# Two-batch transport attention with a routed expert layer: where the first batch's expert results are put back in token order

## Chip, cores and metric

One core of one Trainium2 chip (trn2). The metric is the device time of one execution in microseconds (us), lower is better. The hardware profiler's record of one execution gives the span and the rows quoted below.

## The reference, cut to what matters

```python
x = x + conv_ref(ln_c(x), W, b)      # a transport plan between 1024 pixels, times the values
t = to_tokens(x)                     # [2, 1024, 128]
t = t + ffn_ref(ln_t(t), Wg, bg, W1, b1, W2, b2)
x = from_tokens(t)

def ffn_ref(x, ...):                 # 8 experts, 2 per token
    xf = x.reshape(-1, D)
    top_w, top_i = top_k(xf @ Wg + bg, 2);  top_w = softmax(top_w)
    out = 0
    for e in range(8):
        h = gelu(xf @ W1[e] + b1[e])
        out += w_dense[:, e:e+1] * (h @ W2[e] + b2[e])

def conv_ref(x, W, b):
    q, k, v = ...                    # scaled products of the normed pixels
    u    = logm - logsumexp(q k^T, rows)
    vpot = logm - logsumexp(q k^T + u, columns)
    out  = exp(q k^T + u + vpot) v
```

The input x is 2 x 128 channels x 32 x 32 in fp32: two batches of 1024 tokens of 128 channels, and the hidden width is 512.

## The kernel before, in words

The five engines run programs written out by hand and meet at semaphores; each engine and each DMA queue takes its work in the order of its program. Batch 0's attention comes first, then batch 1's, then the expert tiles of both batches, then a tail.

**Attention of one batch.** A row stage takes eight tiles of 128 rows: TensorE makes the logits (L480), VectorE copies them out with the row minimum (`row_guard`, L914), ScalarE takes the exponentials with the row sum (`row_exps`, L729). ScalarE then takes the logarithms (`row_log`, L739, in two parts), VectorE makes the row terms (`row_logsumexp`, L921), TensorE spreads them (`spread_lse`, L511) and ScalarE copies them to `lse_bc` (`copy_lse`, L746). A column stage takes eight column tiles: transposes (`col_logits`, L504), `col_logit` (L930), `col_exps` (L752), `scale_v` (L937, L941), and the value product `plan_v` (L522), which sums all eight in PSUM. VectorE then adds the sum to x (L1138); its semaphore is `t_done`.

**Routing of one batch.** TensorE turns x into tokens (`route_tokens`, L538) and forms the gate logits (`route_gate`, L546). VectorE computes mean and variance, the two best experts and a slot for every (token, choice) pair (`route_stats` to `route_slots`, L960 to L1049). ScalarE writes the normed tokens (`route_norm`, L762). For batch 0 this is woven into the row stage of batch 1, with the second half of `route_norm` (tokens 0 to 3) one by one in the first four column steps (L802). For batch 1 it is woven into the first expert steps (`within`, L1163).

**Sorting tokens.** A batch's 2048 (token, choice) pairs are sorted by expert and padded to 23 tiles of 128 rows. GpSimd scatters the normed tokens into a DRAM scratch with 16 indirect DMAs a batch (L408). Batch 0's rows are 128 floats wide; batch 1's are 129, the last being the place in token order to which the result shall go, so VectorE makes a second copy of the normed tokens (`copy_normed`, L1161). The scratch of batch 0 is cleared with zeros by one DMA (L291), that of batch 1 is filled with pads from two buffers (L295); batch 0's column stage begins after both (`zero_filled`).

**Expert tiles.** SP loads tile g into one of ROWS = 8 buffers (L311). In step p TensorE runs `hidden(p)` (eight matmul instructions, L647), the transpose `tokens(p + 2)` (L567) and `outputs(p - 1)` (eight, L656); tiles 0 and 1 are transposed at L626, ahead of the last `plan_v` of batch 1. ScalarE copies the transposed tokens (L811) and takes the gelus (L818). VectorE copies the expert's first weights (L1080) and adds the second bias into the result buffer (`add_bias`, L1150), of which each batch has RING = 4.

**Results before.** ScalarE's queue stores the results of batch 0 tile by tile in sorted order (`store_y`, L822). When all 23 have landed (L424), GpSimd gathers them to token order with 16 indirect DMAs (`gather_y`, L421): two ahead, then one between every two scatters of batch 1's results, and four after the last of them. Batch 1's results are scattered straight to token order with 23 indirect DMAs (`scatter_y`, L416). A buffer is free when its scatter has landed; `add_bias` waits for that (L1148). From tile 31 on the load of tile g also waits for the scatter of tile g - 8, because that scatter reads its addresses from the tile's last column (L309).

**Tail.** SP waits for all scatters of batch 1 and loads them in four quarters (L316). ScalarE scales the first choice (`scale_first`, L855), VectorE adds the second (`combine`, L1207), TensorE turns a quarter back (`mix`, L635), VectorE adds it to x (`add_mixed`, L1155), SP stores it. The order of the eight quarters is `MIX_ORDER` (L245): three of batch 0, four of batch 1, the last of batch 0.

Of the kernel before, what the change touches and what calls it, by code (L numbers as in the profile page):

```python
# [13 lines left out]
P = 128  # L14
# [4 lines left out]
def metaformer_block(  # L19
# [27 lines left out]
    ROWS = 2 * RING  # L47
# [7 lines left out]
    with ExitStack() as ctx:  # L55
# [22 lines left out]
        zeros = sb("zeros", [P, C])  # L78
# [46 lines left out]
        xs_sb = sb("xs_sb", [P, ROWS, C + 1])  # L125
# [11 lines left out]
        xf_tok = [seeds[:, 0:N].rearrange("p (t c) -> p t c", c=C), xf_rows[:, 0, :, 0:C]]  # L137
        ys0_sb, ys1_sb = (xn[:, k, :].rearrange("p (r c) -> p r c", c=C) for k in range(2))
# [3 lines left out]
        y0_tok = negz[:, :, :].rearrange("p k (t c) -> p k t c", c=C)  # L142

        y1_quarters = lse_bc[:, :, :].rearrange("p b n -> p (b n)").rearrange("p (q r c) -> p q r c", q=QUARTERS, c=C)
        y1_tok = y1_quarters.rearrange("p q (k t) c -> p k q t c", k=TOP)
# [15 lines left out]
        conv_in, gate_in, zero_filled = sem("conv_in"), sem("gate_in"), sem("zero_filled")  # L161
# [3 lines left out]
        zeroed, zeros_set, consts_set, bias_set = sem("zeroed"), sem("zeros_set"), sem("consts_set"), sem("bias_set")  # L165
# [20 lines left out]
        y1_in = [sem(f"y1_in{q}") for q in range(QUARTERS)]  # L186
        xs_in = [sem(f"xs_in{r}") for r in range(ROWS)]
        ys0_out, ys1_out = ([sem(f"ys{b}_out{r}") for r in range(RING)] for b in range(B))
# [3 lines left out]
        y0_in = [sem(f"y0_in{i}") for i in range(NT)]  # L192
# [25 lines left out]
        SECOND = TB + 2  # L218
# [8 lines left out]
        def mix_bank(b, q):  # L227

            n = (mixed(b, q) - 1) % QUARTERS
            return (ps_a if n < 2 else ps_h)[:, n % 2, 0:N // QUARTERS]  # L230
# [4 lines left out]
        def y_of(b, k, i):  # L235

            return y0_tok[:, k, i, :] if b == 0 else y1_tok[:, k, i * QUARTERS // NT, i % (NT // QUARTERS), :]
# [6 lines left out]
        EARLY = QUARTERS - 1  # L244
        MIX_ORDER = [*((0, q) for q in range(EARLY)), *((1, q) for q in range(QUARTERS)), (0, EARLY)]  # L245

        def mixed(b, q):
            return MIX_ORDER.index((b, q)) + 1

# [34 lines left out]
        def _(sp):  # L284
            for u in range(N_X):
                sp.dma_start(x_sb[:, u // 2, cols(u % 2)], x[u // 2, :, cols(u % 2)]).then_inc(x_in[u], 16)
                if u == 1:
                    sp.dma_start(conv_wt_sb[:, :], conv_wt).then_inc(conv_in, 16)

            sp.wait_ge(zeros_set, 1)  # L290
            sp.dma_start(xs0_dram.rearrange("(g p) c -> p g c", p=P),  # L291
                         zeros[:, :].unsqueeze(1).to_broadcast([P, TB, C])).then_inc(zero_filled, 16)
            sp.wait_ge(pads_set, 2)
            for pad, (at, to) in zip(pads, PADS):
                sp.dma_start(xs1_dram[at * P:to * P, :].rearrange("(g p) c -> p g c", p=P), pad).then_inc(zero_filled, 16)  # L295
# [6 lines left out]

            for b in range(B):
                sp.wait_ge(scattered[b], 16 * TOP * NT)
                for g in range(b * TB, (b + 1) * TB):
                    if ROWS <= g < TB + ROWS:
                        sp.wait_ge(xs_tr, g - ROWS + 1)
                    elif g >= TB + ROWS:
                        sp.wait_ge(ys1_out[g % RING], 16 * ((g - ROWS - TB) // RING + 1))  # L309
                    tile_rows = slice((g - b * TB) * P, (g - b * TB + 1) * P)  # L310
                    sp.dma_start(xs_sb[:, g % ROWS, 0:C + b], (xs0_dram, xs1_dram)[b][tile_rows, :]).then_inc(xs_in[g % ROWS], 16)  # L311
            for r in range(RING):
                sp.wait_ge(ys1_out[r], 16 * len([g for g in range(TB, G) if g % RING == r]))
            for q in range(QUARTERS):
                rows = TOP * N // QUARTERS
                sp.dma_start(y1_quarters[:, q], ys1_dram[q * rows:(q + 1) * rows, :].rearrange("(k t p) c -> p (k t) c", k=TOP, p=P))\  # L316
                    .then_inc(y1_in[q], 16)

            sp.wait_ge(out_done, mixed(0, EARLY - 1))
            sp.dma_start(out[0, :, 0:EARLY * N // QUARTERS], x_sb[:, 0, 0:EARLY * N // QUARTERS]).then_inc(stored, 16)  # L320
            for b, q in MIX_ORDER[EARLY:]:
                sp.wait_ge(out_done, mixed(b, q))
                sp.dma_start(out[b, :, quarter(q)], x_sb[:, b, quarter(q)]).then_inc(stored, 16)
            sp.wait_ge(stored, 16 * (1 + len(MIX_ORDER[EARLY:])))

        @block.gpsimd
        def _(pool):
            pool.memset(mean_w[:, :], 1.0 / C).then_inc(norm_consts, 1)
            pool.memset(eps_col[:, :], EPS_C).then_inc(norm_consts, 1)
            pool.memset(zeros[:, :], 0.0).then_inc(zeros_set, 1)  # L330
# [54 lines left out]

            route_rstd()


            pool.wait_ge(zero_filled, 16 * 3)
            for b in range(B):  # L390
                if b == 1:
                    pool.wait_ge(scattered[0], 16 * TOP * NT)
                    for k in range(TOP):

                        quarter_rows = N // QUARTERS
                        pool.iota(xf_rows[:, k, :, C:C + 1].rearrange("p t o -> p (t o)").bitcast(I32),
                                  pattern=[[TOP * quarter_rows, QUARTERS], [P, NT // QUARTERS]], base=k * quarter_rows,
                                  channel_multiplier=1).then_inc(dst_set, 1)
                pool.wait_ge(slots_done, b + 1)
                if b == 1:  # L400
                    pool.wait_ge(dst_set, TOP)
                for n, i in enumerate((*range(NT // 2, NT), *range(NT // 2))):
                    if n % (NT // 2) == 0:

                        pool.wait_ge((xf_done, xf_copied)[b], n // (NT // 2) + 1)
                    for k in range(TOP):
                        to, row = (xs0_dram, xf_tok[0][:, i, :]) if b == 0 else (xs1_dram, xf_rows[:, k, i, :])
                        pool.indirect_dma_start(to, bass.IndirectOffsetOnAxis(slot_of[:, b, k, i:i + 1], 0), row, None)\  # L408
                            .then_inc(scattered[b], 16)

            def scatter_y(g):
                pool.wait_ge(xs_in[g % ROWS], 16 * (g // ROWS + 1))
                pool.wait_ge(y_done, g + 1)
                pool.indirect_dma_start(ys1_dram, bass.IndirectOffsetOnAxis(xs_sb[:, g % ROWS, C:C + 1].bitcast(I32), 0),  # L416
                                        ys1_sb[:, g % RING, :], None).then_inc(ys1_out[g % RING], 16)

            def gather_y(n):
                i, k = n // TOP, n % TOP  # L420
                pool.indirect_dma_start(y0_tok[:, k, i, :], None, ys0_dram,  # L421
                                        bass.IndirectOffsetOnAxis(slot_of[:, 0, k, i:i + 1], 0)).then_inc(y0_in[i], 16)

            for r in range(RING):  # L424
                pool.wait_ge(ys0_out[r], 16 * len(range(r, TB, RING)))
            gathered = 2
            for n in range(gathered):
                gather_y(n)
# [7 lines left out]
            for n in range(GATHERED_EARLY, TOP * NT):  # L436
                gather_y(n)
# [815 lines left out]
```

## Time and profile before

| | us |
|---|---|
| median of three runs | 233.13 |
| lowest and highest | 232.05, 233.47 |
| profiled execution, device time | 231.78 |
| span of its trace | 229.8 |
| PE, ACT, DVE, POOL busy | 198.8, 136.1, 124.3, 79.1 |

The profiled execution's time is 2.0 us more than its span, for what lies around the trace. PE is TensorE (PEld its weight loads), DVE VectorE, ACT ScalarE, POOL GpSimd, SP the engine that issues most DMAs. The granted clock (PEclk) is a share of full speed, 2.4 GHz; 0.50 is 1.2 GHz. "Idle before <-X" tells how long an engine stood still before a group and what ended that.

### The profile page before, as it was taken

The page shows a single profiled execution, that of the slowest core. Times are in us where ns is not written, and L with a number is a line of the kernel's source. Part 1 is how long each engine was busy: PE and PEld are TensorE (multiplying, and loading weights), DVE is VectorE, ACT ScalarE, POOL GpSimd, SP SyncE. Part 2 cuts the span into 40 slices and gives each one's busy share as a digit, 9 for nine tenths or more (in the row PEclk, how much of TensorE's full clock was granted, in tenths as well). Part 3 has the DMA queues.
Part 4 walks back from the last instruction along what each step waited for, and adds up shares of the span by engine and source line. Part 5 has one row for each costly group of instructions (what it writes and reads, how often), then busy time and mean ns, then how long its engine had stood idle before and what let it go on. Part 6 is the DMA issues. An engine that isn't in the chain of part 4 may idle for free.

```text
span 229.8 us, 4436 instructions
## 1 busy us (share of the span) xinstructions
PE 198.8 (86%) x1274; PEld 159.4 (69%) x1274; DVE 124.3 (54%) x391; ACT 136.1 (59%) x371; POOL 79.1 (34%) x161
## 2 busy tenths in 40 slices
PE   3897998899999957899599899999997899999423
PEld 0375876455568746464298899999996899999211
DVE  0275895698568995865288763333332133332535
ACT  2357597974633756665346676666666266666532
POOL 8200000000002237357100077730017777777740
PEclk9999999999999999999999999999999799999955
DMA  4999980000000001101321244324101323331193
GB/s 118 352 216 225 353 316 5 3 0 0 3 0 0 0 13 49 34 23 57 92 60 36 58 112 109 117 82 117 36 14 57 83 85 91 87 89 51 48 280 125
DMA packets 25702, 20.65 MB, mean 90 GB/s; under 512 B 4064, under 2 KB 21728, under 8 KB 25680
## 3 DMA queue, kind: packets, MB, share of 16 engines
q1 hardware_dynamic: 19520, 14.13, 22.8%
q0 software_dynamic: 2272, 4.67, 6.4%
q10 hardware_dynamic: 3888, 1.58, 2.5%
q8 instruction: 11, 0.18, 0.4%
q14 instruction: 11, 0.09, 0.1%
HBM read 11.18 MB, written 9.20 MB: 89 GB/s over the span
## 4 chain that ended last, share of the span: by engine, by line
PE 48%; issue 13%; POOL 11%; DVE 10%; DMA 10%; ACT 4%; SPq 1%; DVEq 0%; POOLq 0%; ACTq 0%
PE ps_s L656 10%; PE ps_s L647 10%; PE ps_o L522 7%; PE ps_s L480 5%; POOL ys_scratch L416 5%; POOL negz L421 3%; POOL xs_scratch L408 3%; PE ps_s L504 3%; DMA conv_wt_sb<-conv_wt 2%; DVE s_rows L914 2%; DMA lse_bc<-ys_scratch 2%; PE ps_a L450 2%; DMA ys_scratch<-xn,xs_sb 2%; PE ps_o L480 2%; DMA xs_sb<-xs_scratch 2%
## 5 line engine op out<-in xcount | busy, mean ns | idle before, releaser
L818 ACT ACTIVATE plan<-ps_s,w_now 128x128 f32<-128x128 f32 x184 | 52.4, 368 | 34.7 <-PE ps_s L647 32.0
L656 PE MATMUL ps_s<-w_sb,plan 128*128 x368 | 50.0, 280 | 1.6 <-DVE xn L1150 1.2
L647 PE MATMUL ps_s<-xt_sb,w_now 128*128 128x128 f32 x368 | 50.0, 280 | 0.0
L656 PEld LDWEIGHTS ps_s<-w_sb,plan 128*128 128x128 f32 x368 | 45.5, 195 | 2.2 <-issue 2.0
L647 PEld LDWEIGHTS ps_s<-xt_sb,w_now 128*128 128x128 f32 x368 | 45.7, 195 | 0.6 <-issue 0.5
L408 POOL DMA_INDIRECT xs_scratch<-seeds,slot_of x32 | 31.1, 973 | 42.3 <-DVE slot_of L1049 28.1
L1150 DVE TENSOR_TENSOR xn<-ps_s,b_sb 128x128 f32<-128x128 f32 x46 | 13.4, 292 | 55.7 <-PE ps_s L656 51.5
L522 PE MATMUL ps_o<-plan,vs_sb 128*128 128x512 f32 x64 | 30.6, 600 | 2.4 <-ACT plan L752 1.9
L729 ACT ACTIVATE plan<-s_rows,row_min 128x1024 f32<-128x1024 f32 x16 | 18.4, 1151 | 15.8 <-DVE s_rows L914 15.0
L416 POOL DMA_INDIRECT ys_scratch<-xn,xs_sb x23 | 22.3, 968 | 7.5 <-issue 6.0
L752 ACT ACTIVATE plan<-negz,col_min 128x1024 f32<-128x1024 f32 x16 | 18.3, 1145 | 10.4 <-PE ps_o L522 6.9
L421 POOL DMA_INDIRECT negz<-ys_scratch,slot_of x16 | 15.7, 978 | 24.0 <-DMA ys_scratch<-xn 19.4
L930 DVE CUSTOM_DVE_ANT_0 negz<-ps_s,lse_bc 128x1024 f32<-128x1024 f32 x16 | 19.4, 1222 | 7.5 <-PE ps_s L504 5.2
L376 POOL TENSOR_TENSOR rsq<-rsq 128x8 f32<-128x8 f32 x3 | 0.6, 198 | 65.5 <-DVE rsq L984 65.3
L504 PEld LDWEIGHTS ps_s<-ident,s_rows 128*128 128x128 f32 x128 | 14.6, 141 | 10.6 <-issue 5.3
L1080 DVE COPY w_now<-w_sb 128x516 f32 x46 | 19.7, 430 | 0.6 <-issue 0.6
L504 PE MATMUL ps_s<-ident,s_rows 128*128 128x128 f32 x128 | 16.6, 274 | 3.9 <-DVE s_rows L914 2.8
L522 PEld LDWEIGHTS ps_o<-plan,vs_sb 128*128 128x128 f32 x64 | 10.9, 190 | 12.4 <-issue 10.0
L914 DVE TENSOR_SCALAR_CACHE_REDUCE s_rows<-ps_s 128x1024 f32<-128x1024 f32 x12 | 14.6, 1223 | 1.5 <-PE ps_s L480 0.8
L567 PE MATMUL ps_o<-ident,xs_sb 128*128 128x128 f32 x44 | 12.3, 279 | 2.7 <-DMA xs_sb<-xs_scratch 2.7
L811 ACT ACTIVATE xt_sb<-ps_o 128x128 f32<-128x128 f32 x44 | 12.9, 293 | 1.9 <-PE ps_o L567 1.9
L446 PE MATMUL ps_a<-x_sb,mean_w 128*128 128x512 f32 x8 | 6.2, 864 | 4.1 <-DMA x_sb<-x 4.1
(155 smaller groups left out, 249.1 us busy)
## 6 DMA issues: line engine op xcount, KB each, us to landing
w_sb<-w SPq DMA_DIRECT2D x2, 2048.0 KB, 15.6
xs_sb<-xs_scratch SPq DMA_DIRECT2D x23, 64.5 KB, 1.8
xs_scratch<-zeros SPq DMA_DIRECT2D x1, 1472.0 KB, 10.0
xs_sb<-xs_scratch SPq DMA_DIRECT2D x23, 64.0 KB, 2.1
ys_scratch<-xn ACTq DMA_DIRECT2D x23, 64.0 KB, 1.9
x_sb<-x SPq DMA_DIRECT2D x4, 256.0 KB, 5.3
lse_bc<-ys_scratch SPq DMA_DIRECT2D x4, 256.0 KB, 4.0
xs_scratch<-negz SPq DMA_DIRECT2D x1, 774.0 KB, 14.6
```

Of the source, the lines that this page charges most:

```text
L408: pool.indirect_dma_start(to, bass.IndirectOffsetOnAxis(slot_of[:, b, k, i:i + 1], 0), row, None)\
L416: pool.indirect_dma_start(ys1_dram, bass.IndirectOffsetOnAxis(xs_sb[:, g % ROWS, C:C + 1].bitcast(I32), 0), ys1_sb[:, g % RING, :], None). ...
L421: pool.indirect_dma_start(y0_tok[:, k, i, :], None, ys0_dram, bass.IndirectOffsetOnAxis(slot_of[:, 0, k, i:i + 1], 0)).then_inc(y0_in[i], 16)
L504: mm = pe.transpose(ps_s[:, i % 2, k // (NT // 2), tile(k % (NT // 2))], s_rows[:, k, tile(i)], ident[:, :])
L522: mm = pe.matmul(ps_o[:, h, :], vs_sb[:, j % 2, :], plan[:, j % 2, cols(h)], start=(i == 0), stop=(i == NT - 1))
L647: mm = pe.matmul(ps_h[:, g % 2, tile(k)], w1_now[:, g % RING, tile(k)], xt_sb[:, g % 2, :], start=True, stop=True)
L656: mm = pe.matmul(ps_y[:, g % 2, :], act_g[:, g % 4, tile(k)], w2_sb[:, bass.ds(expert[g], 1), k, :].rearrange("p o c -> p (o c)"), start=( ...
L729: act.activation(plan[:, j % 2, :], s_rows[:, j % NT, :], ACT.Exp, bias=row_min[:, j:j + 1], scale=-1.0, accum_out=row_sum[:, j:j + 1])\
L818: ins = act.activation(act_g[:, g % 4, tile(k)], ps_h[:, g % 2, tile(k)], ACT.Gelu, bias=w1_now[:, g % RING, H + k:H + k + 1])
L914: dve.tensor_scalar(s_rows[:, j % NT, :], row_buf(j % NT).rearrange("p h n -> p (h n)"), 0.0, BIG, ALU.add, ALU.min, accum_out=row_min[:, ...
L930: dve.tensor_tensor_reduce(out=negz[:, j % 2, :], in0=ps_s[:, j % 2].rearrange("p h n -> p (h n)"), in1=lse_bc[:, j // NT, :], scale=1.0, ...
L1080: dve.tensor_copy(w1_now[:, g % RING, :], w1_sb[:, bass.ds(expert[g], 1), :].rearrange("p o h -> p (o h)"))\
```

## The change

Batch 0 gets the same rows of 129 floats, the same pads and the same scatter to token order as batch 1. Row buffers become 24 (over the memory of the first projections, hence the wait for `row_mm`) and result buffers 16, shared by both batches. GpSimd scatters batch 0's tokens, then the results of tiles 0 to 3, then batch 1's tokens, then the results of tiles 4 to 45. Batch 0 is loaded back with four plain DMAs; VectorE does both its scale and its sum (`combine_first`) in expert steps 37 to 44, and TensorE turns its quarters in steps 39, 41, 43 and 45. `route_norm` of tokens 0 to 3 moves into the row stage, two `copy_normed` for batch 0 join it, and the last value product comes before the first two token transposes. ScalarE no longer stores results.

```diff
-    ROWS = 2 * RING
+    ROWS = 24
+    RESULTS = 16
-        SECOND = TB + 2
+        MIX_FIRST = 37
+        MIXES = [MIX_FIRST + (q + 1) * NT // QUARTERS for q in range(QUARTERS)]
...
-            sp.wait_ge(zeros_set, 1)
-            sp.dma_start(xs0_dram.rearrange("(g p) c -> p g c", p=P),
-                         zeros[:, :].unsqueeze(1).to_broadcast([P, TB, C])).then_inc(zero_filled, 16)
             sp.wait_ge(pads_set, 2)
+            for xs_dram in (xs0_dram, xs1_dram):
+                for pad, (at, to) in zip(pads, PADS):
+                    sp.dma_start(xs_dram[at * P:to * P, :].rearrange("(g p) c -> p g c", p=P), pad).then_inc(pads_in, 16)
...
+            sp.wait_ge(row_mm, B * NT)
             for b in range(B):
                 sp.wait_ge(scattered[b], 16 * TOP * NT)
                 for g in range(b * TB, (b + 1) * TB):
-                    if ROWS <= g < TB + ROWS:
-                        sp.wait_ge(xs_tr, g - ROWS + 1)
-                    elif g >= TB + ROWS:
-                        sp.wait_ge(ys1_out[g % RING], 16 * ((g - ROWS - TB) // RING + 1))
+                    if g >= ROWS:
+                        sp.wait_ge(ys_out[(g - ROWS) % RESULTS], scatters((g - ROWS) % RESULTS, g - ROWS + 1))
...
+            for b in range(B):
+                for r in range(RESULTS):
+                    sp.wait_ge(ys_out[r], scatters(r, (b + 1) * TB))
+                for q in range(QUARTERS):
+                    sp.dma_start((y0_quarters, y1_quarters)[b][:, q], ...).then_inc(y_in[b][q], 16)
+                if b == 0:
+                    for h in range(2):
+                        sp.wait_ge(out_done, mixed(0, 2 * h + 1))
+                        sp.dma_start(out[0, :, cols(h)], x_sb[:, 0, cols(h)]).then_inc(stored, 16)
...
@@ GpSimd
+            FIRST_RESULTS = 4
+            scatter_x(0)
+            for g in range(FIRST_RESULTS):
+                scatter_y(g)
+            scatter_x(1)
+            for g in range(FIRST_RESULTS, G):
+                scatter_y(g)
...
@@ TensorE
-                    if b + 1 == B and i == NT - 2:
+                    if b + 1 == B and i == NT - 1:
                         tokens(0)
                         tokens(1)
...
+                if p in MIXES:
+                    mix(0, MIXES.index(p))
...
@@ ScalarE
+                    if b >= 1 and i in (4, 5):
+                        for k in range(2 * (i - 4), 2 * (i - 3)):
+                            route_norm(b - 1, k)
...
-                    if b >= 1 and i < NT // 2:
-                        route_norm(b - 1, i)
...
-                if 2 <= p < SECOND:
-                    store_y(p - 2)
...
@@ VectorE
                         if i == 4:
                             route_slots(b - 1)
+                            copy_normed(b - 1, 0)
                 row_logsumexp(b, 0)
+                if b >= 1:
+                    copy_normed(b - 1, 1)
                 row_logsumexp(b, 1)
...
+            def combine_first(i):
+                q = i * QUARTERS // NT
+                if i in (quarter_tiles(q).start,):
+                    dve.wait_ge(y_in[0][q], 16)
+                dve.tensor_scalar(y_of(0, 0, i), y_of(0, 0, i), gate_wt[:, 0, 0, i:i + 1], None, ALU.mult).then_inc(scaled_first, 1)
+                dve.wait_ge(scaled_first, i + 1)
+                ins = dve.scalar_tensor_tensor(y_of(0, 1, i), y_of(0, 1, i), gate_wt[:, 0, 1, i:i + 1], y_of(0, 0, i), ALU.mult, ALU.add)
...
+                elif place == 1 and MIX_FIRST <= p < MIX_FIRST + NT:
+                    combine_first(p - MIX_FIRST)
+                elif place == 0 and p - 1 in MIXES:
+                    add_mixed(0, MIXES.index(p - 1))
```

## Rows read from the trace of the kernel before

**Rows 1.** Windows: length, busy us per engine, PEclk, DMA share, GB/s.

```profile
130.00:166.00 36.00, 36.00 (x322) 35.92 (x321) 14.86 (x49) 25.10 (x96) 15.56 (x16) 1.00 0.35 93
213.00:230.00 17.00, 5.80 (x24) 2.89 (x24) 8.08 (x28) 6.36 (x18) 5.97 (x7) 0.63 0.49 151
```

**Rows 2.** Chain that ended last, 165 to 190 us: start, length.

```profile
167.03 3.39 DMA ys_scratch<-xn
...
175.07 2.28 DMA ys_scratch<-xn,xs_sb
...
177.37 1.77 DMA xs_sb<-xs_scratch
```

**Rows 3.** Timeline of TensorE, 158 to 192 us: start, length, engine, line, operation.

```profile
175.27 0.97 PEld L647 LDWEIGHTS ps_s<-xt_sb,w_now 128*128 128x128 f32 x8
...
179.18 0.33 PE L567 MATMUL ps_o<-ident,xs_sb 128*128 128x128 f32 x1 [2.74 <-DMA xs_sb<-xs_scratch]
...
185.68 0.97 PEld L647 LDWEIGHTS ps_s<-xt_sb,w_now 128*128 128x128 f32 x8
...
187.58 0.97 PEld L647 LDWEIGHTS ps_s<-xt_sb,w_now 128*128 128x128 f32 x8
```

**Rows 4.** TensorE after an earlier idle stretch (timeline); a 1 us window.

```profile
85.53 0.98 PE L504 MATMUL ps_s<-ident,s_rows 128*128 128x128 f32 x7 [2.66 <-DVE s_rows L914]
...
180.00:181.00 1.00, 1.00 (x7) 1.00 (x7) 0.00 (x0) 0.00 (x0) 0.78 (x1) 0.50 0.22 70
```

**Rows 5.** Chain (the DMA row) and timeline at the end of batch 1's attention.

```profile
108.32 2.24 DMA xs_scratch<-seeds,slot_of
...
108.19 1.96 PE L522 MATMUL ps_o<-plan,vs_sb 128*128 128x512 f32 x4 [0.30 <-DVE vs_sb L941]
...
113.14 1.89 PE L522 MATMUL ps_o<-plan,vs_sb 128*128 128x512 f32 x4
...
116.41 1.09 PE L538 MATMUL ps_a<-ident,x_sb 128*128 128x128 f32 x8 [0.27 <-DVE x_sb L1138]
```

**Rows 6.** ScalarE in batch 1's row stage (timeline); a group by line.

```profile
76.86 1.49 ACT L762 ACTIVATE seeds<-ps_a,rsq 128x128 f32<-128x128 f32 x4
...
84.36 1.15 ACT L729 ACTIVATE plan<-s_rows,row_min 128x1024 f32<-128x1024 f32 x1 [1.94 <-DVE s_rows L914]
...
88.01 0.20 ACT L739 ACTIVATE row_ln<-row_sum 128x2 f32<-128x2 f32 x1
...
L1161 DVE COPY seeds<-seeds 128x512 f32<-128x512 f32 x2 | 0.8, 424 | 0.2 <-ACT seeds L762 0.2
```

**Rows 7.** Timeline: two GpSimd scatters, a VectorE copy during the second.

```profile
131.72 1.00 POOL L408 DMA_INDIRECT xs_scratch<-seeds,slot_of  x1 [20.59 <-DVE slot_of L1049]
...
188.03 0.96 POOL L416 DMA_INDIRECT ys_scratch<-xn,xs_sb  x1 [0.30 <-issue]
...
188.28 0.43 DVE L1080 COPY w_now<-w_sb 128x516 f32 x1
```

**Rows 8.** Tail: timeline, with one row of the chain, one by line.

```profile
214.25 0.29 DVE L1150 TENSOR_TENSOR xn<-ps_s,b_sb 128x128 f32<-128x128 f32 x1 [1.29 <-PE ps_s L656]
...
215.30 2.23 DMA ys_scratch<-xn,xs_sb
...
224.14 0.69 ACT L855 ACTIVATE lse_bc<-lse_bc,gate_wt 128x128 f32<-128x128 f32 x2
...
226.28 0.42 DVE L1155 TENSOR_TENSOR x_sb<-x_sb,ps_s 128x256 f32<-128x256 f32 x1
...
227.15 0.42 DVE L1155 TENSOR_TENSOR x_sb<-x_sb,ps_s 128x256 f32<-128x256 f32 x1 [0.44 <-PE ps_s L635]
...
L1207 DVE SCALAR_TENSOR_TENSOR lse_bc<-lse_bc,gate_wt 128x128 f32<-128x128 f32 x8 | 2.5, 350 | 4.7 <-ACT lse_bc L855 4.7
```

**Rows 9.** A window while pads are written; ScalarE's first `copy_lse` (timeline).

```profile
18.00:19.00 1.00, 1.00 (x4) 0.52 (x3) 0.69 (x1) 1.00 (x3) 0.00 (x0) 1.00 1.22 128
...
37.02 1.08 ACT L746 ACTIVATE lse_bc<-ps_o 128x512 f32<-128x512 f32 x2 [0.51 <-PE ps_o L511]
```

More of the change, by code:

```diff
@@ L191, in metaformer_block @@
         y_mm, y_done = sem("y_mm"), sem("y_done")
-        y0_in = [sem(f"y0_in{i}") for i in range(NT)]
+        scaled_first = sem("scaled_first")
         scaled, combined, mix_mm, out_done, stored = (
@@ L235, in y_of, with scatters @@
         def y_of(b, k, i):
-            return y0_tok[:, k, i, :] if b == 0 else y1_tok[:, k, i * QUARTERS // NT, i % (NT // QUARTERS), :]
+            return y_tok[b][:, k, i * QUARTERS // NT, i % (NT // QUARTERS), :]
         def token_bank(g):
             return ps_h[:, g, 0:P] if g < 2 else ps_x
-        EARLY = QUARTERS - 1
-        MIX_ORDER = [*((0, q) for q in range(EARLY)), *((1, q) for q in range(QUARTERS)), (0, EARLY)]
         def mixed(b, q):
-            return MIX_ORDER.index((b, q)) + 1
+            return b * QUARTERS + q + 1
+        def scatters(r, tiles):
+            return 16 * len([g for g in range(tiles) if g % RESULTS == r])
         def quarter(q):
@@ L312, in _ @@
[L312 to L324, printed above, removed]
+                    sp.dma_start(xs_sb[:, g % ROWS, :], (xs0_dram, xs1_dram)[b][tile_rows, :]).then_inc(xs_in[g % ROWS], 16)
+            for b in range(B):
+                for r in range(RESULTS):
+                    sp.wait_ge(ys_out[r], scatters(r, (b + 1) * TB))
+                for q in range(QUARTERS):
+                    rows = TOP * N // QUARTERS
+                    sp.dma_start((y0_quarters, y1_quarters)[b][:, q],
+                                 (ys0_dram, ys1_dram)[b][q * rows:(q + 1) * rows, :].rearrange("(k t p) c -> p (k t) c", k=TOP, p=P))\
+                        .then_inc(y_in[b][q], 16)
+                if b == 0:
+                    for h in range(2):
+                        sp.wait_ge(out_done, mixed(0, 2 * h + 1))
+                        sp.dma_start(out[0, :, cols(h)], x_sb[:, 0, cols(h)]).then_inc(stored, 16)
+                else:
+                    for q in range(QUARTERS):
+                        sp.wait_ge(out_done, mixed(1, q))
+                        sp.dma_start(out[1, :, quarter(q)], x_sb[:, 1, quarter(q)]).then_inc(stored, 16)
@@ L326, in _ @@
+            sp.wait_ge(stored, 16 * (2 + QUARTERS))
         @block.gpsimd
@@ L682, in _ @@
                     pe.wait_ge(map_done, B)
+                if p in MIXES:
+                    mix(0, MIXES.index(p))
                 experts_of(mybir.EngineType.PE, range(p + LOOK, min(p + LOOK + 1, G)), expert)
[L684 to L685 removed]
+            for q in range(QUARTERS):
+                mix(1, q)
         @block.scalar
@@ L1081, in first_weights, with copy_normed @@
                     .then_inc(w1_set, 1)
+            def copy_normed(b, n):
+                half = (slice(NT // 2, NT), slice(0, NT // 2))[n]
+                dve.wait_ge(xf_done, 2 * b + n + 1)
+                dve.tensor_copy(xf_rows[:, 1, half, 0:C], xf_rows[:, 0, half, 0:C]).then_inc(xf_copied, 1)
             for b in range(B):
```

156 lines of the change are left out of this document (58 added, 98 removed).

## The prediction

> **What bounds the kernel now.** I read the windows first, then the chain of waits, then the timeline where the chain leaves TensorE. The windows show two different places: in the expert steps TensorE is busy in all 36 of 36 us, in the last 17 us in only 5.8 [rows 1]. So in the steps only TensorE's own work or a hole in it counts, and in the tail only the chain. The chain shows one hole, where the batches meet: it leaves TensorE for the last store of batch 0's results, a scatter of 2.28 us, and a load of 1.77 us that had to wait for that scatter [rows 2]. GpSimd could scatter nothing of batch 1 until all of batch 0 was stored and three gathers were issued, and with four result buffers and eight row buffers both VectorE and the loads ran into that. In the timeline TensorE stands idle for 2.74 us there [rows 3], and afterwards its clock is granted at 0.50, which is 1.2 GHz [rows 4].
>
> **The change, part by part.** Starts and durations are of the profiled execution: 231.78 us with a span of 229.8.
>
> *The hole between the batches goes: -4.7.* From the products of 175.27 to those of 185.68 three steps take 10.41 us, where one takes 1.90 when undisturbed (185.68 to 187.58) [rows 3]: 10.41 - 3 x 1.90 = 4.7. It goes if no new wait stands there, so I followed GpSimd's new queue. It scatters batch 1's tokens at the old time, from 131.7 [rows 7], 16 at 1.27 each (an issue of 0.96 after a pause of 0.30 [rows 7]), to 152.0; then the result of tile g starts at 152.0 + 1.28 x (g - 4). Batch 0's last result is stored at 167.0 [rows 2], so that of tile g is due at about 167.0 - 1.89 x (22 - g). Tile 20, the first to reuse a buffer that had to queue, is due at 163.2 and needs tile 4's scatter, landed at 154.3 (2.3 after its issue [rows 2]): 9 us to spare, and 0.6 more with every tile, since results come every 1.9 and leave every 1.28. The queue has caught up at about tile 35. The loads up to tile 45 wait for scatters of tiles 0 to 21 and have more room still. Behind them in SP's queue, batch 0's reload starts when tile 22's scatter has landed, 177.4; the same four loads in the tail, scatter's landing to last quarter in use, take 217.5 to 224.1, 6.6 us [rows 8], so 184.0. VectorE wants them in step 37, 13 steps after tile 22, at 191.6. 7 us to spare. What comes late next if a cover fails is that wait: VectorE would stand in `combine_first` with `add_bias` behind it.
>
> *Batch 0's turn moves into the steps: +0.9.* Eight transposes, at the pace of the eight L538 that took 1.09 with their last drain [rows 5], cost 0.9 of TensorE that nothing hides. VectorE's share is hidden: it is busy 14.9 of 36 us [rows 1], that is 0.8 of a 1.9 us step; a scale and a sum at 0.35 each, or less [rows 8], and every second step an add of 0.42 [rows 8] make 1.9 in the worst step and 1.5 in the others, and its results are wanted more than a step later. If nothing absorbed it, eight steps at 0.1: +0.8, my upper bound.
>
> *End of batch 1's attention: -2.2.* The last value product started at 113.14, behind two transposes that waited for the last token scatter of batch 0 (issued at 108.32) and its load; the product ahead of it was over at 108.19 + 1.96 = 110.15 [rows 5]. Put first, it runs from 110.15 to 112.0; the two transposes, two copies of 0.3 on ScalarE and the first expert products (0.9) follow until 114.0, a third transpose until 114.2, and batch 1's `route_tokens` starts there, not at 116.41 [rows 5]: -2.2. The scatter will not be late, because GpSimd's pause for tokens 0 to 3 goes with the move of `route_norm`; loads now have until 112. Bounds: 0 if the transposes were to wait as before, -3.0 if all of the product's advance came through.
>
> *Row stage of batch 1: +1.2.* One `copy_normed`, 0.42, stands before VectorE's row copy 5, and two `route_norm`, 1.49 / 4 each [rows 6], stand between ScalarE's exponentials 5 and 6. From 84.36 to the logarithm at 88.01 ScalarE does three exponentials of 1.15 without a gap [rows 6], so both lengthen the path: 0.42 + 0.75 = 1.2. The other two `route_norm` fall into the 1.94 us of idling ahead of 84.36, and the second copy into VectorE's wait for the last logarithm. Taking the four out of the column stage gains nothing, as TensorE sets the pace there. Bounds 0.4 and 1.6.
>
> *TensorE's clock after that: +0.7.* TensorE waits for the same row copies: it stood idle 2.66 us and came back at full clock (seven transposes in 0.98), while at the batches' border 2.74 us of idling were followed by 0.50 [rows 3, 4]. With 0.42 more it would be 3.1, beyond the row that fell. Some 15 transposes of 0.11 would then take twice as long, 1.7, of which the 1.0 or so that ScalarE's delay gives them is covered. Bounds 0 and 1.7. So the expert steps start 2.2 - 1.2 - 0.7 = 0.3 earlier.
>
> *Tail: -1.5.* The last add of batch 0 came after the last of batch 1, 227.15 against 226.28 [rows 8]: -0.9. The four late gathers go, a quarter megabyte beside the megabyte that is loaded between 217.5 and 224.1 [rows 8]; a fifth of that time is 1.3, and I take half, -0.6, since the loads begin with latency. Bounds 0 (the last quarter as late as before, and a store in the way) and -2.2.
>
> *Start.* Zeros of 1.47 MB give way to pads of the same size. While pads are written the core moves 128 GB/s [rows 9], so all four, 2.97 MB, take 23 us; begun as late as 10 they would be down at 33, and ScalarE needs them at 37.0 [rows 9]. Hidden, and so are the weight loads behind them, wanted after 110. Past 37.0 each us would cost one.
>
> Sum: -4.7 + 0.9 - 0.3 - 1.5 = -5.6, so 226.2 for the profiled execution. The median of the runs stands 1.35 above it; on that scale I forecast 233.13 - 5.6 = 227.5. With all bounds at their good end (-3.0 + 0.4 at the attention's end, -4.7, +0.9, -2.2) it is 224.5; with the bad ends (0 + 1.6 + 1.7, -4.7, +1.7, 0) 233.4, but it would take all of them at once; two of them together (a clock of +1.7 and no gain in the tail) give 230.0.
>
> **A rule that speaks against it.** The Trainium skill, "SBUF — State Buffer", section "Who interferes with whom", says that a VectorE copy in its two-port mode locks GpSimd out of their shared port for the whole instruction, and GpSimd writes the descriptors of its DMAs through it. Here a scatter begun at 188.03, with a weight copy of 0.43 inside it, took 0.96, no more than others [rows 7]. By the rule every result scatter beside a weight copy would take 0.43 longer, and the first rival below would be true; by the row it is not.
>
> **Rivals.**
>
> *GpSimd becomes the bound (slower).* From 131.7 on it has 16 + 42 scatters. At 1.28 they could be over at 205.9, before the last result (214.5 - 0.3 - 4.7 + 0.9 = 210.4). From a pitch of 1.36 on they end later than that result; at 1.46 they end at 216.4 and the gain is gone; at 1.71 (1.28 + 0.43) they end at 230.9, 20.5 late, some 248 on the median's scale. For it: it is the busiest queue of the new kernel, and VectorE gets sixteen more instructions on SBUF data. Against it: the scatter that held the copy. 0.04.
>
> *Another wait takes the hole's place.* Batch 0's reload comes after step 37 would like it, or VectorE's fuller steps 37 to 44 hold up `outputs`, and the hole is dug elsewhere, with its clock: 2 to 4 of the 4.7 come back, 229.5 to 231.5. For it: the reload is last in SP's queue behind all loads, and one step in two fills VectorE. Against it: 7 us to spare. 0.10.
>
> *The pads are late.* If they land after 37.0, batch 0's column stage waits one for one; begun at 10, they would have to be written at 99 GB/s, not 128, to land 3 us late. 230.5. 0.03.
>
> **How the numbers follow.** The forecast has 0.83 and its own range is 224.5 to 230.0; the second rival widens it to 230.8. A measurement here tells apart about 1%, 2.3 us: faster means below 230.8, which takes the forecast's 0.83 and about half of the second rival and the pads, 0.89; within 1%: 0.07; slower: 0.04.
>
> **What would show it.** Right: no idling of TensorE over 0.5 us between the steps; GpSimd scattering without a pause from about 131 to 190, at 1.28; `combine_first` without a wait on the reload; the last value product straight behind the one before it; no quarter of batch 0 after the last result. The row stage's last logarithm should come about 1.2 later and transposes after it perhaps at 0.50. Wrong: a wait of VectorE on a scatter or on the reload, a last scatter that starts over 1.5 us after its result, or a hole ahead of the first column stage.

## The result and the profile after

The changed kernel takes 223.7 us (median of 10 runs, 222.38 to 224.23), the kernel before 232.09 (10 runs, 229.82 to 233.56): a ratio of 0.9655, 95% interval 0.9613 to 0.9696, 8.4 us less. Two later comparisons gave 0.9684 (0.9633 to 0.9735) and 0.9701 (0.9654 to 0.9749). The forecast was 227.5 with a range of 224.5 to 230.8: the direction is right, the gain is half as large again as the 5.6 forecast, and the time lies 0.8 below the range. Of the 3.8 us between forecast and median, 2.0 lie in the stretches of the table below. The other 1.8 are the scale: the forecast set the median 1.35 above the profiled execution, from three runs (233.13); over ten runs of the kernel before it stands 0.31 above (232.09), and that of the changed kernel lies 0.45 below the profile used here.

The first profile of the changed kernel (225.83 us) caught an execution in which TensorE worked some 3 us of the expert steps at half clock; the sums below are made on a second one, 224.15 us with a span of 222.3, and the first serves where the clock is the subject. Against the profile before (231.78 us) that is 7.6 less.

| stretch, starts in us | before | changed | difference | forecast |
|---|---|---|---|---|
| start to batch 0's first row copy | 24.21 | 23.72 | -0.5 | 0 |
| to batch 1's last row logarithm | 63.80 | 64.81 | +1.0 | +1.2 |
| to `route_tokens` of batch 1 | 28.40 | 25.46 | -2.9 | -2.2, clock +0.7 |
| to the last result | 97.84 | 93.64 | -4.2 | -4.7 + 0.9 |
| to the last add | 12.90 | 11.93 | -1.0 | -1.5 |
| to the end of the span | 2.65 | 2.74 | +0.1 | 0 |

Windows of the changed kernel, columns as in [rows 1]:

```profile
130.00:166.00 36.00, 36.00 (x323) 35.88 (x322) 14.49 (x45) 24.88 (x96) 27.29 (x29) 1.00 0.29 83
166.00:188.00 22.00, 22.00 (x199) 21.95 (x197) 7.25 (x23) 15.13 (x58) 16.70 (x18) 1.00 0.42 121
188.00:205.00 17.00, 17.00 (x154) 16.99 (x153) 10.41 (x35) 10.95 (x43) 8.63 (x9) 1.00 0.17 56
```

TensorE is busy in 75.00 of 75 us at full clock: the hole of [rows 3] is gone and nothing took its place. GpSimd went from 15.56 to 27.29 busy us in the first window, which is where the new queue shows. Its timeline:

```profile
102.95 0.96 POOL L402 DMA_INDIRECT xs_scratch<-seeds,slot_of  x1 [0.30 <-issue]
...
129.34 0.96 POOL L402 DMA_INDIRECT xs_scratch<-seeds,slot_of  x1 [0.30 <-DVE slot_of L1026]
...
149.71 0.96 POOL L408 DMA_INDIRECT ys_scratch<-s_rows,qk_hi  x1 [0.31 <-issue]
...
186.46 0.96 POOL L408 DMA_INDIRECT ys_scratch<-s_rows,qk_hi  x1 [0.30 <-issue]
187.72 0.96 POOL L408 DMA_INDIRECT ys_scratch<-s_rows,qk_hi  x1 [0.30 <-issue]
189.52 1.01 POOL L408 DMA_INDIRECT ys_scratch<-s_rows,qk_hi  x1 [0.84 <-DVE s_rows L1131]
...
208.68 0.96 POOL L408 DMA_INDIRECT ys_scratch<-s_rows,qk_hi  x1 [0.62 <-issue]
```

From 129.34 it runs with no pause but the usual 0.30, one scatter in 1.27 as in [rows 7], and has caught up after 187.72: from then on it waits for each result ("<-DVE s_rows L1131"). The first line is the last token scatter of batch 0, 5.4 us earlier than in [rows 5]; the reason is this line of the kernel before, where GpSimd waits for ScalarE's normed tokens in the column stage:

```profile
99.48 0.95 POOL L408 DMA_INDIRECT xs_scratch<-seeds,slot_of  x1 [5.38 <-ACT seeds L762]
```

TensorE of the changed kernel at the end of batch 1's attention, the place of [rows 5]:

```profile
106.34 5.84 PE L504 MATMUL ps_o<-plan,vs_sb 128*128 128x512 f32 x12
112.02 0.38 PE L549 MATMUL ps_s<-ident,qk_hi 128*128 128x128 f32 x2
112.92 1.13 PE L631 MATMUL ps_s<-xt_sb,w_now 128*128 128x128 f32 x8 [0.52 <-ACT xt_sb L800]
113.88 0.27 PE L549 MATMUL ps_o<-ident,qk_hi 128*128 128x128 f32 x1
113.99 1.04 PE L520 MATMUL ps_a<-ident,x_sb 128*128 128x128 f32 x8
```

Three value products follow each other in one row of twelve, both token transposes follow without a wait, and the only idling left is 0.52 for ScalarE's copies. Batch 0's turn in the steps, on TensorE and on VectorE:

```profile
191.97 1.06 PE L631 MATMUL ps_s<-xt_sb,w_now 128*128 128x128 f32 x8
...
193.86 0.38 PE L619 MATMUL ps_a<-ident,negz 128*128 128x128 f32 x2
194.08 1.06 PE L631 MATMUL ps_s<-xt_sb,w_now 128*128 128x128 f32 x8
```

```profile
186.57 0.29 DVE L1131 TENSOR_TENSOR s_rows<-ps_s,b_sb 128x128 f32<-128x128 f32 x1 [1.25 <-PE ps_s L640]
186.79 0.43 DVE L1057 COPY w_now<-w_sb 128x516 f32 x1
...
189.03 0.28 DVE L1143 TENSOR_SCALAR negz<-negz,gate_wt 128x128 f32<-128x128 f32 x1
189.34 0.35 DVE L1145 SCALAR_TENSOR_TENSOR negz<-negz,gate_wt 128x128 f32<-128x128 f32 x1
```

A step with two transposes takes 2.11 (191.97 to 194.08), one without 1.90. `combine_first` (L1143) has no bracket: it never waits for the reload, which SP issued at 175.05, forecast 177.4. The tail, chain and then VectorE, beside [rows 8]:

```profile
208.68 2.24 DMA ys_scratch<-s_rows,qk_hi
```

```profile
207.63 0.29 DVE L1131 TENSOR_TENSOR s_rows<-ps_s,b_sb 128x128 f32<-128x128 f32 x1 [0.96 <-PE ps_s L640]
...
219.56 0.42 DVE L1136 TENSOR_TENSOR x_sb<-x_sb,ps_s 128x256 f32<-128x256 f32 x1 [0.43 <-PE ps_s L619]
```

The last add of batch 1 comes 11.93 after the last result. Before it came 12.03 after (226.28 - 214.25), and that of batch 0 0.87 later. So the order of the adds gave 0.9, and the rest of the tail 0.1 in this pair of profiles. Over the other profiles the add of batch 1 comes 12.36 after the last result in the two experiments with the old queue and buffers, and 11.67 to 12.14 in the changed kernel and its variants (without the one with slowed scatters), so the four gathers that went may have given some 0.3.

### The profile page after: what moved, and what is told of

The parts are those of the page before. It is cut to its first block, busy times and chain, and to the rows that moved or that the text cites. A ratio compares the mean times of both kernels' runs of the same rounds, so it can differ in the third digit from the quotient of the medians.

```text
span 224.0 us, 4447 instructions
## 1 busy us (share of the span) xinstructions
PE 197.8 (88%) x1274; PEld 160.3 (72%) x1274; DVE 126.9 (57%) x401; ACT 133.7 (60%) x363; POOL 85.7 (38%) x167
## 4 chain that ended last, share of the span: by engine, by line
PE 73%; DVE 9%; issue 6%; DMA 5%; ACT 4%; SPq 1%; POOL 0%; DVEq 0%; POOLq 0%; ACTq 0%
PE ps_s L631 19%; PE ps_s L640 19%; PE ps_o L504 11%; PE ps_s L462 5%; PE ps_s L486 5%; DMA conv_wt_sb<-conv_wt 2%; PE ps_o L549 2%; DVE s_rows L891 2%; PE ps_a L432 2%; DMA lse_bc<-ys_scratch 2%; PE ps_o L462 2%; PE ps_a L444 2%; PE ps_o L554 1%; ACT qk_hi L704 1%; ACT qk L708 1%
## 5 line engine op out<-in xcount | busy, mean ns | idle before, releaser
L408 POOL DMA_INDIRECT ys_scratch<-s_rows,qk_hi x46 | 44.7, 972 | 42.7 <-DVE s_rows L1131 35.6
L1131 DVE TENSOR_TENSOR s_rows<-ps_s,b_sb 128x128 f32<-128x128 f32 x46 | 13.4, 292 | 47.0 <-PE ps_s L640 46.5
L486 PE MATMUL ps_s<-ident,s_rows 128*128 128x128 f32 x128 | 17.2, 280 | 3.9 <-DVE s_rows L891 3.2
L549 PE MATMUL ps_o<-ident,qk_hi 128*128 128x128 f32 x44 | 12.2, 276 | 0.0
L462 PE MATMUL ps_s<-qk_hi 128*128 128x512 f32 x24 | 7.8, 407 | 1.4 <-DVE qk_lo L279 1.4
```

The costliest lines, as they stand in the source:

```text
L408: pool.indirect_dma_start((ys0_dram, ys1_dram)[g // TB], bass.IndirectOffsetOnAxis(xs_sb[:, g % ROWS, C:C + 1].bitcast(I32), 0), ys_sb[:, ...
L462: mm = pe.matmul(out[:, h, :], a[:, b, stat, tile(i)], c[:, b, mov, cols(h)], start=(part == 0), stop=(part == 2))
L486: mm = pe.transpose(ps_s[:, i % 2, k // (NT // 2), tile(k % (NT // 2))], s_rows[:, k, tile(i)], ident[:, :])
```

## The experiments

**The start.** The kernel before with its zero fill held back until the pads are made:

```diff
+            sp.wait_ge(pads_set, 2)
             sp.dma_start(xs0_dram..., zeros...).then_inc(zero_filled, 16)
-            sp.wait_ge(pads_set, 2)
```

> The kernel before, with the zero fill issued after the pads are ready, 1.4 us later, and nothing else. Theory (the zero fill beside the input loads held them up, and the change wins at its start by issuing nothing big before 4.4 us): VectorE's first instruction about 0.5 us earlier than 7.0, its first row copy at 23.3 and not 24.2, and the whole 0.9 us shorter. Rival (the 0.9 us at the start of the changed kernel is scatter of the input loads from run to run): first row copy within 0.2 us of 24.2, no change of the whole.

Measured 229.67 (12 runs), ratio 0.9944 (0.990 to 0.9988), 1.3 less. The first VectorE instruction waits for the first weights; with the zeros later these land 0.6 earlier (first row: kernel before; second: experiment):

```profile
7.00 0.21 DVE L894 TENSOR_SCALAR qk_bias_s<-qk_bias 128x1 f32<-128x1 f32 x2 [7.00 <-DMA conv_wt_sb<-conv_wt]
```

```profile
6.42 0.21 DVE L894 TENSOR_SCALAR qk_bias_s<-qk_bias 128x1 f32<-128x1 f32 x2 [6.42 <-DMA conv_wt_sb<-conv_wt]
```

The same from the other side, the changed kernel with the transfer put back (into the scratch of batch 0's results, whose rows are written over later):

```diff
+            sp.wait_ge(zeros_set, 1)
+            sp.dma_start(ys0_dram[0:TB * P, :]..., zeros...).then_inc(pads_in, 16)
             sp.wait_ge(pads_set, 2)
```

> The changed kernel with one DMA put back: 1.47 MB of zeros written at the start, while the first loads run, into the scratch of batch 0's results, which is written over later. Theory (the first loads share their engines with that transfer, which the change took away): the first loads land about 0.5 us later, the first VectorE instruction starts at about 7.0 instead of 6.5, and the kernel is slower by 0.5 to 1.3, 224.5 to 225.5. Rival (the start of the changed kernel was early by the scatter from execution to execution): the same landing times and 224.

> The changed kernel itself, beside the two others on one chip: 224 by both theories, first VectorE instruction at 6.4 to 6.6.

224.8 (ratio 0.9753, 0.9705 to 0.9801) against 224.11 for the changed kernel beside it (0.9701). The intervals overlap, but the landing moves as expected: the first weights take 5.3 us from issue to landing instead of 4.8, and VectorE starts at 6.99 instead of 6.50 (rows of the experiment, then of the changed kernel):

```profile
6.99 0.21 DVE L876 TENSOR_SCALAR qk_bias_s<-qk_bias 128x1 f32<-128x1 f32 x2 [6.99 <-DMA conv_wt_sb<-conv_wt]
```

```profile
6.50 0.22 DVE L871 TENSOR_SCALAR qk_bias_s<-qk_bias 128x1 f32<-128x1 f32 x2 [6.50 <-DMA conv_wt_sb<-conv_wt]
```

The early write of 1.47 MB costs the first weights 0.5 to 0.6 us in both directions: over all profiles the first VectorE instruction starts at 6.99 to 7.07 with it (four profiles) and at 6.42 to 6.53 without (nine). The first experiment gained more, 1.3 with an interval from 0.3 to 2.3. That may be scatter of the stage behind (last section), but it is not shown: the first row copy starts at 23.48 to 25.05 with the early write and at 21.95 to 23.72 without, 1.4 apart on average. So 0.5 is what is shown, and the write may cost more.

**The hole.** The kernel before with 24 row buffers and 16 result buffers for batch 1, nothing else:

```diff
-    ROWS = 2 * RING
+    ROWS = 24
+    RESULTS = 16
...
-                elif g >= TB + RING:
-                    dve.wait_ge(ys1_out[g % RING], 16 * ((g - RING - TB) // RING + 1))
+                elif g >= TB + RESULTS:
+                    dve.wait_ge(ys1_out[(g - TB) % RESULTS], 16 * ((g - TB) // RESULTS))
```

> The kernel before with 24 row buffers and 16 result buffers for batch 1, GpSimd's queue unchanged (12 gathers ahead of or between the scatters). Theory (the buffers are what closes the hole): TensorE idles nowhere between the batches and the whole is 4.7 us shorter. Rival (GpSimd's queue is the second bound behind the hole): the hole closes, but GpSimd starts at 171.3 as before and has 35 instructions of 1.28 us up to the last scatter, so that scatter starts at 215 to 216 again, some 5 us after its result, and the whole moves by less than 1 us.

230.97, ratio 0.9984 (0.9934 to 1.0034): no gain. A window of TensorE, GpSimd's timeline and VectorE's last result, from an execution of 233.2 us:

```profile
166.00:188.00 22.00, 22.00 (x198) 22.00 (x198) 7.69 (x24) 14.93 (x58) 11.44 (x12) 1.00 0.23 62
```

```profile
173.20 0.98 POOL L423 DMA_INDIRECT negz<-ys_scratch,slot_of  x1 [19.23 <-DMA ys_scratch<-xn]
...
216.74 0.95 POOL L418 DMA_INDIRECT ys_scratch<-s_rows,qk_hi  x1 [0.30 <-issue]
```

```profile
211.73 0.29 DVE L1152 TENSOR_TENSOR s_rows<-ps_s,b_sb 128x128 f32<-128x128 f32 x1 [1.29 <-PE ps_s L658]
```

The hole is gone, yet the last scatter starts 5.0 us after its result, where it was 1.05 in [rows 8]. GpSimd stands 19 us until all of batch 0 is stored and then cannot catch up, with gathers between its scatters. So behind the hole stood GpSimd's own queue, and the buffers alone gain nothing. Whether the shorter queue would gain without the buffers was not run. The queue shows in the kernel before already, where the chain that ended last runs on GpSimd from the batches' border to the last scatter:

```profile
186.75 0.98 POOL ys_scratch L416
...
213.72 0.88 POOL ys_scratch L416
```

**GpSimd as the bound.** The changed kernel with a write of 256 columns to an unused buffer before each of the 62 scatters behind the first sixteen:

```diff
+                step_done(pool.memset(slack[:, :], 0.0))
                 pool.indirect_dma_start((ys0_dram, ys1_dram)[g // TB], ...
```

> The changed kernel with a fill of 256 columns, and a wait for it, ahead of each of GpSimd's 62 scatters of batch 1's tokens and of the results; it raises their pitch from 1.27 to an estimated 1.6 us. Theory (GpSimd has little to spare in this kernel: 58 scatters from 129.6 on, so from 1.36 on it sets the end): scatters without a pause to the end, the last one starting at 220 to 222, 11 or 12 us after its result, and the whole some 11 us longer. Rival (its slack hides it): less than 2 us longer.

238.17 (2 runs), ratio 1.0291 (1.0197 to 1.0385). GpSimd's last scatters and VectorE's last result:

```profile
220.85 0.96 POOL L412 DMA_INDIRECT ys_scratch<-s_rows,qk_hi  x1 [0.28 <-POOL slack L411]
221.81 0.33 POOL L411 MEMSET slack<- 128x256 f32 x1
222.41 0.97 POOL L412 DMA_INDIRECT ys_scratch<-s_rows,qk_hi  x1 [0.28 <-POOL slack L411]
```

```profile
208.79 0.29 DVE L1135 TENSOR_TENSOR s_rows<-ps_s,b_sb 128x128 f32<-128x128 f32 x1 [0.96 <-PE ps_s L644]
```

At a pitch of 1.56 the last scatter starts 13.6 us after its result, which itself is not late, and the whole kernel loses 13.9 against 224.29. The first rival's mechanism is real and its price of the right size (131.7 + 58 x 1.56 is 222.2, and the last scatter began at 222.41); at 1.27 it doesn't apply.

**The end of the attention.** Two single parts: the kernel before with the value product ahead of the tokens, and the changed kernel with the tokens back ahead of it.

```diff
-                    if b + 1 == B and i == NT - 2:
+                    if b + 1 == B and i == NT - 1:
                         tokens(0)
```

> The kernel before with only the last value product put ahead of the first two token transposes. Theory (the order alone is worth most of that part): the product ends at 112.0 while the tokens land at 112.3, the first expert products start near 113.4, batch 1's token transposes near 114.6 where they were at 116.4, and the whole is 1.5 to 2 us shorter. Rival (the earlier scatter of batch 0 is what counts): less than 0.5 us.

```diff
-                    if b + 1 == B and i == NT - 1:
+                    if b + 1 == B and i == NT - 2:
                         tokens(0)
```

> The changed kernel with the first two token transposes back ahead of the last value product. Theory of the early scatter (the data are there by 107 us, so the order hardly matters any more): within 0.5 us of the changed kernel, no wait of TensorE for a load at that place. Rival (the order itself is worth 2 us): 1.5 to 2 us longer than the changed kernel.

The product first, alone, gives 228.18, ratio 0.9916 (0.9882 to 0.9951). The tokens back in the changed kernel give 223.81, no different from its 223.7 to 224.3 (ratio 0.9738, 0.9705 to 0.9771; the changed kernel was not run in that comparison, so a small difference either way is not told apart). TensorE in the first, then in the second:

```profile
108.77 3.67 PE L522 MATMUL ps_o<-plan,vs_sb 128*128 128x512 f32 x8 [0.29 <-DVE vs_sb L941]
113.02 0.33 PE L567 MATMUL ps_s<-ident,xs_sb 128*128 128x128 f32 x1 [0.58 <-DMA xs_sb<-xs_scratch]
113.72 0.33 PE L567 MATMUL ps_s<-ident,xs_sb 128*128 128x128 f32 x1 [0.37 <-DMA xs_sb<-xs_scratch]
114.52 1.13 PE L647 MATMUL ps_s<-xt_sb,w_now 128*128 128x128 f32 x8 [0.47 <-ACT xt_sb L811]
```

```profile
110.03 0.38 PE L549 MATMUL ps_s<-ident,qk_hi 128*128 128x128 f32 x2
110.25 1.88 PE L504 MATMUL ps_o<-plan,vs_sb 128*128 128x512 f32 x4
111.97 1.05 PE L631 MATMUL ps_s<-xt_sb,w_now 128*128 128x128 f32 x8
```

In the first the loads are still late, and the tokens wait behind the product. In the second they are there at 110.03, before they are wanted, and the product covers ScalarE's copies. From the first value product to `route_tokens` it is 23.44 us before (92.97 to 116.41), 22.03 with the order alone, 20.28 with the early scatter alone, 20.68 with both. So the order alone takes 1.4 off this stretch and the earlier scatter alone 3.2; with the earlier scatter, the order adds nothing.

**The row stage.** The changed kernel with `route_norm` of tokens 2 and 3 behind `copy_lse`, one `copy_normed` in the wait for the last logarithm and the other in the column stage:

```diff
-                    if b >= 1 and i in (4, 5):
+                    if b >= 1 and i == 4:
+                        for k in range(2):
...
+                if b >= 1:
+                    for k in range(2, NT // 2):
+                        route_norm(b - 1, k)
...
-                            copy_normed(b - 1, 0)
                 row_logsumexp(b, 0)
                 if b >= 1:
-                    copy_normed(b - 1, 1)
+                    copy_normed(b - 1, 0)
...
+                    if b >= 1 and i == 1:
+                        copy_normed(b - 1, 1)
```

> The changed kernel with the normed tokens 2 and 3 taken out of the row stage (done behind copy_lse), and both copies of VectorE out of its row copies (one into the wait for the last logarithm, one behind the second column logit). Theory (the row stage's additions are on the path, 1.2 us): ScalarE's last logarithm about 1.0 earlier against the first row copy of batch 1, TensorE's idling ahead of the column transposes 2.6 and not 3.0, and the whole 0.8 to 1.5 us shorter than the changed kernel. Rival (the column stage or the tokens' scatter takes it back): within 0.3 us, or a wait of TensorE for a token load ahead of the expert tiles.

> The changed kernel itself, to stand beside the others on one chip. Theory (its loads at the start land 0.5 us earlier in every execution, the rest of the start scatters): VectorE's first instruction at 6.4 to 6.6, where the kernels with the early zero fill had 7.0 to 7.1; the first row copy anywhere between 21.9 and 23.4. Rival (all of it scatters): VectorE's first instruction at about 7.0 again. Time near 223.7.

222.81 (0.9631, 0.9558 to 0.9703) beside 224.29 (0.9684). From the first row copy to the last logarithm it takes 63.78 us (21.99 to 85.77), in the changed kernel 64.80: the 1.0 is back. The intervals of the whole overlap; the stretch is 64.78 to 64.81 in all three profiles of the changed kernel, and 63.80 again with both repairs below.

The changed kernel with eleven products whose results are not used in TensorE's idle time ahead of the column transposes:

```diff
+                else:
+                    pe.wait_ge(slots_done, b)
+                    keep_warm(11, ps_a[:, 1, 2 * P:3 * P])
```

> The changed kernel with eleven idle products of TensorE in its 3.0 us of idling at the end of batch 1's row stage. Theory (the idling is what lowers the clock to 0.50 just after it): PEclk stays at 1.00 from 84 to 92, the spread of the row terms ends about 0.5 earlier, and the whole is 0.4 to 0.7 us shorter than the changed kernel. Rival (the clock falls for another reason, or the transposes are covered anyway): 0.50 again, or no change of the whole.

223.59 (0.9659, 0.9593 to 0.9724): no difference that can be told. In its profile the granted clock is 1.00 in every window from 82 to 92, but so it is in the second profile of the changed kernel, so this does not show that the products hold it. Both together:

> Both repairs of the row stage in one kernel: the normed tokens and their copies behind the logarithms, and eleven products with nothing to wait for in TensorE's idle time ahead of the column transposes. Theory: what the changed kernel still loses there is the 1.0 us of ScalarE's and VectorE's extra work, which the first edit gives back, and the lower clock behind the idle time, which the second prevents in the executions where it would fall; the second edit moves nothing else. So at most 0.5 us better than the first edit alone, about 222.5, and the clock at 1.00 in all windows from 80 to 92. Rival: the eleven products delay the transposes (their last starts less than 0.3 us ahead of the row copy): the same time as the first edit or 0.2 worse.

222.7 (0.9666, 0.9612 to 0.9719) beside 224.11 (0.9701): 1.4 less than the changed kernel, like the first edit alone, though the intervals overlap. These two have the lowest medians measured.

**TensorE's clock.** The forecast let it fall because the idle time would grow from 2.66 to 3.1 us. First profile of the changed kernel (timeline and window), then the second, then the kernel before with the product first:

```profile
84.96 0.98 PE L486 MATMUL ps_s<-ident,s_rows 128*128 128x128 f32 x7 [3.00 <-DVE s_rows L891]
```

```profile
87.00:88.00 1.00, 1.00 (x7) 1.00 (x6) 0.49 (x2) 1.00 (x2) 0.74 (x1) 0.50 0.24 70
```

```profile
85.37 0.98 PE L486 MATMUL ps_s<-ident,s_rows 128*128 128x128 f32 x7 [2.99 <-DVE s_rows L891]
86.51 1.20 PE L486 MATMUL ps_s<-ident,s_rows 128*128 128x128 f32 x9 [0.16 <-DVE s_rows L891]
```

```profile
84.79 0.98 PE L504 MATMUL ps_s<-ident,s_rows 128*128 128x128 f32 x7 [2.66 <-DVE s_rows L914]
85.94 1.96 PE L504 MATMUL ps_s<-ident,s_rows 128*128 128x128 f32 x9 [0.16 <-DVE s_rows L914]
```

After 3.00 us the clock went to 1.2 GHz (0.50), after 2.99 it stayed at 2.4 GHz, and after 2.66 it fell too (nine transposes in 1.96 instead of 1.20), where [rows 4] stayed up with the same 2.66. Over all profiles without the eleven products it fell in two of five after 2.66 to 2.69 us and in four of six after 2.99 to 3.03. So the length of the idle time alone does not decide it. Where it fell in the changed kernel, the stretch from the logarithm to the first value product took 5.42 and 5.44 instead of 4.78: 0.65 us. In the kernel before with the product first it took 6.29, instead of 4.96 in the kernel before: 1.3.

## Why the prediction was right and wrong

Three steps failed: the start was put at nothing, the end of batch 1's attention was credited to the order and sized 0.7 too small, and the scale of the median was taken from three runs.

*What bounds the kernel: right but incomplete.* There is one hole at the batches' border and a chain in the tail. But "in the steps only TensorE's own work or a hole in it counts" leaves out GpSimd's queue, on which the chain of the kernel before runs from 186.75 on; the second experiment shows that closing the hole alone gains nothing against it. The prediction followed that queue in the new kernel and at the hole, but not as a second limit of the old kernel.

*The hole, -4.7: right; batch 0's turn, +0.9: 0.3 too much.* From the products of step 6 to those of step 45 it takes 75.01 us instead of 79.17. Three steps there have two transposes at 0.21 more each, so the hole was 4.16 + 0.63 = 4.8. The turn costs 0.63 on the path: the fourth quarter adds nothing (from the products of step 45 to the last result 3.75 instead of 3.74). The walk along GpSimd's queue held: 149.7 for tile 4 (forecast 152.0), caught up near tile 34 (35), reload issued 2.3 early, no wait behind it.

*End of batch 1's attention: credit misplaced, size wrong.* -2.9 instead of -2.2. The prediction let the tokens start 19.03 us after the first value product; they started after 18.71, because the product ahead of the last one no longer waits 0.30 for VectorE. The prediction had said that taking the four `route_norm` out of the column stage gains nothing; the wait stays (0.29) in the kernel before with the product first, where they are still in it, but no run moved them alone. From the tokens to `route_tokens` it allowed 2.2, measured 1.97, as both transposes and both copies run as pairs. The last 0.2 lies ahead of the first value product. "Put first" was named as the gain and the scatter as what would not be late; it is the scatter that gains, and the order that is dispensable.

*Row stage, +1.2: right, measured +1.0.*

*TensorE's clock, +0.7: wrong as a rule, right as a price.* It was 0.65 in two profiles and 0 in the third. Reading a limit for the idle time out of two rows was the error.

*Tail, -1.5: too much.* The order of the last add gave 0.9, the gathers 0.1 to 0.3 and not 0.6. The four loads, from the first issue to the last landing, take 5.37 instead of 5.63; ahead of them SP now passes 16 semaphores and not four, 0.21 from the scatter's landing to the first issue instead of 0.06. The gathers were priced by their share of the bytes; why they were worth less is not shown.

*Start, 0: failed.* It was called hidden after a look at when the pads are needed. The transfer that leaves was not looked at: it began at 3 us and shared the time with the first loads, for which everything waits. The kernel gained 0.5 there by the paired rows, and perhaps more, where the sum had 0 and no bounds.

*The scale, +1.35: wrong.* A median of three runs set it; over ten it is 0.31. This alone puts the time below the range: with all terms at their good end the kernel gains 8.6, which from 232.09 makes 223.5, and 223.7 lies above that. The start alone would not have: 224.5 - 0.5 is 224.0. On the scale of the profiles the good end is 231.78 - 8.6 = 223.2, and 224.15 lies above it. There the terms missed by -0.5 (start), -0.2 (row stage), -0.7 (end of the attention), -0.7 (clock), -0.4 (steps) and +0.6 (tail, with the end of the span).

*The rule that speaks against it: the row did not test it.* In [rows 7] the copy began 0.25 us after its scatter. Here too the scatter begun at 186.46, with a weight copy from 186.79 on, took 0.96. Where the copy is first, the scatter is longer:

```profile
125.24 0.43 DVE L1057 COPY w_now<-w_sb 128x516 f32 x1
125.38 1.12 POOL L408 DMA_INDIRECT ys_scratch<-s_rows,qk_hi  x1 [2.66 <-DVE s_rows L1131]
```

With 0.29 of the copy left it took 1.12; with 0.27 left 1.10 (130.61), with 0.21 left 1.04 (185.11), with 0.17 left 1.00 (181.29), and with 0.11 or less 0.95 or 0.96. The Trainium skill, "SBUF — State Buffer", "Who interferes with whom", says that of a VectorE instruction in a two-port mode and one of GpSimd the one that issues first has their shared ports for its whole length, and the other waits. For a copy that is first, the trace agrees. For a scatter that is first it agrees only in part: 27 of the 30 copies begun within one took 0.41 to 0.45, as they do alone, and three 0.54 to 0.62. So the delay is real, but these copies cost four of the 62 scatters 0.04 to 0.16 each and not 0.43 for every one; the pitch stayed at 1.27, and the first rival failed for that reason.

## What to carry to other kernels

When a transfer is taken away or moved, ask first who shared the time with it, above all at the start, where the first loads are on the path. When buffers are to fill a hole, follow the queue that empties them to its end: here the buffers alone moved the wait to GpSimd and gained nothing. When two edits aim at one wait, try each alone: the one that brings the data earlier made the reordering superfluous. And when a time is forecast from a median, ask how far that median moves: here three runs had it 1.0 too high, more than the 0.8 by which the range was missed.

## What the runs showed of the hardware

The same four products at the start (the variance of the first two inputs) took 3.78 us in the kernel before, 3.63 to 3.78 in the changed one, and 1.98 in an experiment that doesn't touch them, with a granted clock of 1.00 in every window there (changed kernel, then the experiment with the norms late):

```profile
8.11 3.78 PE L432 MATMUL ps_a<-sq,mean_w 128*128 128x512 f32 x4 [0.30 <-ACT sq L686]
```

```profile
8.08 1.98 PE L432 MATMUL ps_a<-sq,mean_w 128*128 128x512 f32 x4 [0.85 <-ACT sq L686]
```

The 1.8 us reach the first row copy (23.72 and 21.99), more than several of the terms above. The cause stays open: the four profiles with the early zero fill have 3.21 to 3.78 there, the nine without 1.98 to 3.78, and no run tells whether that write has a part in it. The steps themselves are not safe either. In two of the three profiles of the changed kernel (225.83 and 225.54 us) the clock fell between 127 and 128, two us after TensorE had stood idle for 1.15, and one step took 3.41 and 3.43 us instead of 1.98; in the profile of 224.15 us it stayed at 1.00 after the same 1.15. A window of the profile of 225.54 us:

```profile
128.00:129.00 1.00, 1.00 (x6) 1.00 (x6) 0.86 (x5) 0.15 (x1) 0.73 (x1) 0.50 0.25 78
```
